# Selective scan: the decay factors go to four PSUM banks, the C broadcasts to one, the projections of the second half to one

### Which function is being tuned?

```python
def _L1_attn_a_ref(x, norm_scale, in_w, in_b, conv_w, conv_b, xproj_w, dt_w, dt_b, A_log, D, out_w, out_b):
    xn = x * rsqrt(mean(x * x, -1) + EPS) * norm_scale
    hidden, gate = split(xn @ in_w + in_b, 2)
    conv = silu(sum(conv_w[k] * xp[:, k:k + Tlen, :] for k in range(4)) + conv_b)   # xp: hidden, padded
    ts, Bm, Cm = split(conv @ xproj_w)                # 64, 16, 16 columns
    delta = softplus(ts @ dt_w + dt_b)
    A = -exp(A_log)
    def step(state, inp):                             # lax.scan over the steps
        h_t, d_t, g_t, B_t, C_t = inp
        dA = exp(A[None, :, :] * d_t[:, :, None])
        new = dA * state + d_t[:, :, None] * B_t[:, None, :] * h_t[:, :, None]
        y = einsum('bin,bn->bi', new, C_t) + D * h_t
        return (new, y * silu(g_t))
    ...
    return ssm @ out_w + out_b
```

### What was edited?

`da` is no longer in SBUF: ScalarE writes it into four PSUM banks (a ring of four units, two states) and the scan reads it there. To free the banks, C has one bank in place of three, the projections of the second half share one bank in place of two (those of the first half keep two), and the norm's transposes of the second half use the bank that the first half's use. TensorE and ScalarE run one state ahead in place of three. The pieces beside the states are placed anew, `dt` and `g` in two pieces each, `bc` behind `dt`. The arithmetic is the same. In the remaining hunks `PROD[k]` becomes `PROD[c][k]` and `RESULT` becomes `RESULT[c]`.

```diff
@@ -230,7 +230,7 @@
         ssm_buffers(REGION_B, REGION_C, ("sel", [96, SSM_N, P], BF16), ("cw", [P, SSM_K, 2 * P], FP32), ("cv0", half, FP32), ("gs0", half, FP32),
                     ("uz", half, FP32), ("ts", [SSM_R, W], FP32), ("r", [96, W], FP32), ("v0", [96, W], FP32), ("bc", [96, 2, W], BF16),
                     ("negA", [P, 2, SSM_N], FP32), ("ms", [P, SUP], FP32), ("ms2", [P, SUP], FP32))
-        ssm_buffers(REGION_C, REGION_D, ("bs", [P, 2, 2, W], FP32), ("dbu", [P, 6, W], FP32), ("da", [P, 8, W], FP32), ("yb", half, FP32))
+        ssm_buffers(REGION_C, REGION_D, ("bs", [P, 2, 2, W], FP32), ("dbu", [P, 6, W], FP32), ("yb", half, FP32))
         ssm_buffers(REGION_D, None, ("xT", [P, SSM_K - 1 + NT], FP32), ("zr", half, FP32), ("ez", half, FP32), ("lz", half, FP32))
         ssm_sel, ssm_cw = ssm["sel"], ssm["cw"]
         for n in ("cv", "gs", "delta", "du"):
...
@@ -1529,13 +1529,14 @@
-        YBANK, CBANK, TURN_BANK, PROD = banks[0:2], banks[2:5], banks[5], banks[6:8]
-        RESULT = PROD[0]
-        UNITS, ST_RING, SC_RING, DBU_RING, DA_RING, C_RING, HALVES = 2 * SSM_N, 4, 6, 6, 8, 3, NSUP
+        YBANK, CBANK, DABANK = banks[0:2], banks[2:3], banks[3:7]
+        PROD = (banks[6:8], (banks[7], banks[7]))
+        RESULT = (banks[7], banks[6])
+        UNITS, ST_RING, SC_RING, DBU_RING, DA_RING, C_RING, HALVES = 2 * SSM_N, 4, 6, 6, 4, 1, NSUP
         GROUP, GROUPS = 2, SSM_N // 2
-        PRODUCTS = (("c0", "c1", "g0", "g1", "ts", "bc", "dt0", "dt1"), ("c0", "c1", "ts", "bc", "dt0", "dt1", "g0", "g1"))
+        PRODUCTS = (("c0", "c1", "g0", "g1", "ts", "bc", "dt0", "dt1"), ("c0", "c1", "ts", "dt0", "dt1", "bc", "g0", "g1"))
         def turned(c):
             return (1 + len(PRODUCTS[0])) * c
@@ -1546,11 +1547,11 @@
         SSM_BESIDE = {
-            "tensor": ([("norm", 1, -1), ("c0a", 1, 0), ("c0b", 1, 0), ("c1a", 1, 1), ("c1b", 1, 2), ("ts", 1, 5), ("bc", 1, 6), ("dt", 1, 8)],
-                       [("g", 1, 1), ("result", 0, 4), ("open", 1, 7), ("open", 3, 9), ("open", 7, 12)]),
-            "scalar": ([("xn", 1, -3), ("norm", 1, -1), ("c0", 1, 3), ("c1", 1, 5), ("silu0", 1, 5), ("ts", 1, 7), ("bc", 1, 8), ("dt", 1, 10), ("exp", 1, 10), ("mid", 1, 11), ("ln", 1, 11)],
-                       [("g", 1, 3), ("open", 1, 8), ("open", 2, 9), ("silu1", 1, 10), ("open", 4, 11), ("open", 7, 14)]),
-            "vector": ([("rest", 1, 9), ("low", 1, 13), ("sum", 1, 13), ("du", 1, 13)],
+            "tensor": ([("norm", 1, -1), ("c0a", 1, 0), ("c0b", 1, 1), ("c1a", 1, 2), ("c1b", 1, 3), ("ts", 1, 5), ("dt0", 1, 6), ("dt1", 1, 7), ("bc", 1, 8)],
+                       [("g0", 1, 1), ("g1", 1, 2), ("result", 0, 4), ("open", 1, 7), ("open", 3, 9), ("open", 7, 12)]),
+            "scalar": ([("xn", 1, -1), ("norm", 1, -1), ("c0", 1, 2), ("c1", 1, 4), ("silu0", 1, 4), ("ts", 1, 6), ("dt0", 1, 7), ("dt1", 1, 8), ("exp", 1, 8), ("ln", 1, 9), ("bc", 1, 9), ("mid", 1, 11)],
+                       [("g0", 1, 2), ("g1", 1, 3), ("open", 1, 8), ("open", 2, 9), ("silu1", 1, 10), ("open", 4, 11), ("open", 7, 14)]),
+            "vector": ([("rest", 1, 10), ("low", 1, 12), ("sum", 1, 12), ("du", 1, 12)],
                        [("result", 0, 6), ("open", 0, 6), ("open", 4, 10), ("open", 5, 12), ("open", 6, 13)]),
             "gpsimd": ([("bias", 0, 13)],
                        [("y0", 0, 2), ("y1", 0, 3), ("open", 0, 7), ("open", 2, 10)])}
...
@@ -1664,7 +1665,7 @@
                         e.wait_ge(s_last, n + 1 - ST_RING // 2)
                     elif c and n == 0:
                         e.wait_ge(s_last, SSM_N)
-                    V.tensor_tensor_scan(D["st"][:, u % ST_RING, :], D["da"][:, u % DA_RING, :], D["dbu"][:, u % DBU_RING, :],
+                    V.tensor_tensor_scan(D["st"][:, u % ST_RING, :], DABANK[u % DA_RING][:, :], D["dbu"][:, u % DBU_RING, :],
                                          D["last"][:, 2 * n + blk:2 * n + blk + 1] if c % 2 else 0.0,
                                          ALU.mult, ALU.add).then_inc(s_scan, 1)
                 if n == 1 and c:
...
                     if c == 1:
                         before = D["xT"][:, W:W + SSM_K - 1]
                         S.activation(before, before, ACT.Copy, scale=seam[:, 0:1]).then_inc(s_seam, 1)
-                elif what == "g":
-                    for k in range(2):
+                elif what in ("g", "g0", "g1"):
+                    for k in range(2) if what == "g" else (int(what[1]),):
                         ready(product(c, "g0") + k)
-                        S.activation(D["gs"][c % 2][:, k, :], PROD[k][:, :], ACT.Identity, bias=ssm_in_b[:, 2 + k:3 + k]).then_inc(s_evac, 1)
+                        S.activation(D["gs"][c % 2][:, k, :], PROD[c][k][:, :], ACT.Identity, bias=ssm_in_b[:, 2 + k:3 + k]).then_inc(s_evac, 1)
                 elif what in ("c0", "c1"):
                     k = int(what[1])
                     ready(product(c, what))
                     at = SSM_K - 1
                     for v in range(at):
-                        S.activation(D["cv"][c % 2][:, k, v:v + 1], PROD[k][:, v:v + 1], ACT.Identity,
+                        S.activation(D["cv"][c % 2][:, k, v:v + 1], PROD[c][k][:, v:v + 1], ACT.Identity,
                                      bias=(ssm_seam_cb if c % 2 else ssm_cb)[:, k, v:v + 1])
...
@@ -1829,7 +1830,7 @@
                         e.wait_ge(s_delta, 2 * c + blk + 1)
                     if u >= DA_RING:
                         e.wait_ge(s_scan, u + 1 - DA_RING)
-                    S.activation(D["da"][:, u % DA_RING, :], D["delta"][c % 2][:, blk, :], ACT.Exp,
+                    S.activation(DABANK[u % DA_RING][:, :], D["delta"][c % 2][:, blk, :], ACT.Exp,
                                  scale=D["negA"][:, blk, n:n + 1]).then_inc(s_da, 1)
             def back(c, n):
@@ -1842,7 +1843,7 @@
                 prep(*ahead[1:])
                 return
             e.sem_inc(xT_ready, NSUP)
-            ssm_order("scalar", prep, opening, 3, front, back)
+            ssm_order("scalar", prep, opening, 1, front, back)
         def ssm_tensor(e, ln0, opening, ahead=None):
             D = ssm
...
-                    ln_tensor(e, c + ln0, TURN_BANK if c else MISC)
+                    ln_tensor(e, c + ln0, MISC)
                     e.sem_inc(s_prod, 1)
...
-                        e.wait_ge(s_evac, product(c, f"c{k}") - 1)
+                        e.wait_ge(s_evac, product(c, f"c{k}") - (0 if c else 1))
                     for tap in taps:
-                        last = T.matmul(PROD[k][:, :], ssm_cw[:, tap, k * P:(k + 1) * P], xT(tap), start=(tap == 0), stop=(tap == SSM_K - 1))
+                        last = T.matmul(PROD[c][k][:, :], ssm_cw[:, tap, k * P:(k + 1) * P], xT(tap), start=(tap == 0), stop=(tap == SSM_K - 1))
                     if taps[-1] == SSM_K - 1:
                         last.then_inc(s_prod, 1)
                     return
-                if what == "dt":
+                if what[0] == "d":
                     e.wait_ge(s_evac, product(c, "ts") + 1)
-                for blk in range(2):
+                for blk in (int(what[-1]),) if what[-1] in "01" else range(2):
                     name = what if what in PRODUCTS[c] else what + str(blk)
-                    if name == what and blk:
+                    if name in ("ts", "bc") and blk:
                         break
                     at = product(c, name)
-                    e.wait_ge(s_evac, at - 1)
-                    if what == "g":
-                        last = T.matmul(PROD[blk][:, :], ssm_in_w[:, (2 + blk) * P:(3 + blk) * P], xT(SSM_K - 1), start=True, stop=True)
+                    e.wait_ge(s_evac, at - (0 if c else 1))
+                    if name[0] == "g":
+                        last = T.matmul(PROD[c][blk][:, :], ssm_in_w[:, (2 + blk) * P:(3 + blk) * P], xT(SSM_K - 1), start=True, stop=True)
                     elif what == "ts":
                         e.wait_ge(s_silu, c * 2 + 1)
                         for k in range(2):
-                            last = T.matmul(PROD[0][0:SSM_R, :], ssm_xproj[:, k, 0:SSM_R], D["cv"][c % 2][:, k, :],
+                            last = T.matmul(PROD[c][0][0:SSM_R, :], ssm_xproj[:, k, 0:SSM_R], D["cv"][c % 2][:, k, :],
                                             start=(k == 0), stop=(k == 1))
                     elif what == "bc":
                         for k in range(2):
-                            last = T.matmul(PROD[1][0:96, :], ssm_xbc[:, k, :], D["cv"][c % 2][:, k, :], start=(k == 0), stop=(k == 1))
+                            last = T.matmul(PROD[c][1][0:96, :], ssm_xbc[:, k, :], D["cv"][c % 2][:, k, :], start=(k == 0), stop=(k == 1))
                     else:
-                        last = T.matmul(PROD[blk][:, :], ssm_dt_w[:, blk * P:(blk + 1) * P], D["ts"][:, :], start=True, stop=True)
+                        last = T.matmul(PROD[c][blk][:, :], ssm_dt_w[:, blk * P:(blk + 1) * P], D["ts"][:, :], start=True, stop=True)
```

(28 more changed lines are left out.)

### What did one profiled run look like?

The page is one execution under the profiler, slowest core; times in us unless marked ns, Lnnn a source line. Parts: engine busy times, 40 slices in busy tenths (PEclk is TensorE's granted clock), DMA queues, the critical chain, the costliest instruction groups (busy, mean ns, idle before and its releaser), DMA issues. The chain is left out here.

```text
span 671.0 us, 6420 instructions; the slowest of 8 cores (665.7 to 671.0 us)
## 1 busy us (share of the span) xinstructions
PE 477.7 (71%) x1785; PEld 306.7 (46%) x1785; DVE 462.9 (69%) x1023; ACT 297.5 (44%) x503; POOL 321.3 (48%) x258
## 2 busy tenths in 40 slices
PE   0656979989466899997286643757577895696376
PEld 0344767767125677763132211233145673343254
DVE  4258788874424657743899999999966874846455
ACT  0454655436201576648636534336206454322234
POOL 1141565655351356733797787859503462100115
PEclk9986999989656799999599986797778796755579
DMA  7560423220010433310221011101003210000031
GB/s 158 119 158 14 151 78 82 87 87 16 2 31 0 126 102 122 104 58 2 67 91 63 33 63 40 54 31 64 0 3 107 86 57 2 0 1 0 0 96 46
DMA packets 35831, 40.32 MB, mean 60 GB/s; under 512 B 14239, under 2 KB 21660, under 8 KB 35796
## 3 DMA queue, kind: packets, MB, share of 16 engines
q1 hardware_dynamic: 35796, 39.92, 19.9%
HBM read 39.27 MB, written 0.64 MB: 59 GB/s over the span
## 5 line engine op out<-in xcount | busy, mean ns | idle before, releaser
L929 POOL TENSOR_TENSOR mlp_hl<-mlp_h,mlp_hh 128x512 fp32r<-128x512 f32 x95 | 122.4, 1290 | 123.1 <-ACT mlp_hh L873 122.3
L1736 POOL TENSOR_TENSOR ssm_dbu<-ssm_du,ssm_bs 128x512 f32<-128x512 f32 x64 | 116.4, 1844 | 19.0 <-DVE ssm_st L1667 14.9
L945 PE MATMUL bank<-mlp_xh,f_hi 128*128 128x512 f32 x182 | 81.3, 447 | 9.2 <-DVE mlp_h L806 4.3
L873 ACT ACTIVATE mlp_hh<-mlp_h 128x512 fp32r<-128x512 f32 x95 | 59.9, 631 | 58.1 <-PE bank L947 43.6
L1929 PE MATMUL bank<-ssm_sc,ident 128*128 128x512 f32 x128 | 74.3, 713 | 4.3 <-DVE ssm_y L1655 4.3
L794 DVE SCALAR_TENSOR_TENSOR bank<-bank,bu_sb,mlp_sil 128x512 f32<-128x512 f32 x64 | 48.4, 757 | 41.0 <-ACT mlp_sil L885 38.1
L946 PE MATMUL bank<-mlp_xl,f_hi 128*128 128x512 f32 x182 | 75.6, 415 | 0.0
L947 PE MATMUL bank<-mlp_xh,f_lo 128*128 128x512 f32 x182 | 75.4, 414 | 0.0
L806 DVE TENSOR_TENSOR mlp_h<-bank,mlp_wb 128x512 f32<-128x512 f32 x88 | 60.8, 691 | 8.5 <-DMA mlp_wb<-mlp_rows 2.7
L1832 ACT ACTIVATE ssm_da<-ssm_delta,ssm_negA 128x512 f32<-128x512 f32 x64 | 44.0, 716 | 45.6 <-DVE ssm_st L1667 29.9
L885 ACT ACTIVATE mlp_sil<-bank,bg_sb 128x512 f32<-128x512 f32 x64 | 43.8, 684 | 32.5 <-PE bank L947 32.4
(11 more groups left out here) (444 smaller groups left out, 917.2 us busy)
## 6 DMA issues: line engine op xcount, KB each, us to landing
mlp_wb<-mlp_rows SPq DMA_DIRECT2D x128, 128.0 KB, 2.9
ssm_bs<-ssm_rows SPq DMA_DIRECT2D x16, 512.0 KB, 3.7
mlp_wb<-mlp_rows SPq DMA_DIRECT2D x24, 256.0 KB, 3.3
st<-in_L_ffn_w SPq DMA_DIRECT2D x3, 512.0 KB, 5.8
st<-in_L_ffn_Wg SPq DMA_DIRECT2D x2, 512.0 KB, 8.6
st<-in_L_ffn_Wu SPq DMA_DIRECT2D x2, 512.0 KB, 10.7
st<-in_L_ffn_Wd SPq DMA_DIRECT2D x2, 512.0 KB, 7.8
X<-in_L_attn_a_x SPq DMA_DIRECT2D x1, 512.0 KB, 4.4
```

What stands on the lines that cost most here:

```text
L873: nc.scalar.activation(D["hh"][:, b, :], D["h"][:, b, :], ACT.Copy).then_inc(m_hh, 1)
L929: nc.gpsimd.tensor_tensor(D["hl"][:, b, :], D["h"][:, b, :], D["hh"][:, b, :].bitcast(FP32), ALU.subtract).then_inc(m_hl, 1)
L945: nc.tensor.matmul(dst, weights(k, q, 0), hi, start=start, stop=False)
L1736: G.tensor_tensor(D["dbu"][:, u % DBU_RING, :], D["du"][c % 2][:, blk, :], D["bs"][:, g % 2, n % GROUP, :], ALU.mult).then_inc(s_dbu, 1)
```

### How fast was the old version?

| what | value |
|---|---|
| times of three runs, us | 680.63, 671.89, 682.49 (median 680.63) |
| span of the profiled execution, us | 671.0 (cores: 665.7 to 671.0) |
| granted TensorE clock, mean of the profiled core | 0.833 |
| DVE busy, 340 to 480 us | 139.5 of 140 us |
| PE / ACT / POOL busy, 340 to 480 us | 87.7 / 63.2 / 112.2 us |

### What was expected?

VectorE was taken to bound the kernel where the change acts. 30 us gained less 8 given back is 22 us off 680.6 or 671.9, giving 650 to 659; predicted 654 us, range 641 to 667.

### Faster or slower?

Run time went down by 4.3%.

| | before | after |
|---|---|---|
| median of four runs, us | 676.96 (671.89 to 682.49) | 646.21 (644.81 to 648.23) |
| ratio, 95% interval | | 0.957 (0.951 to 0.963) |
| span of the profiled execution, us | 671.0 | 645.8 |
| from the first scan to the end of the last product with C, us | 328.8 to 492.8: 164.1 | 330.2 to 468.9: 138.7 |
| the rest of the span behind it, us | 178.2 | 176.9 |

The kernel is 4.3% faster. The ratio is taken over the fast executions alone, which leaves out the 682.49 us, more than 1.5% above the fastest of the kernel before. Thirteen later executions of the kernel before have a median of 673.45 us (672.1 to 686.4); against that, the 646.21 us are 0.960.

What follows compares the result with a forecast made beforehand.

Steps and rivals of the forecast that it cites:

- main step: VectorE's scans in the selective scan: reading da from PSUM, each takes about its undisturbed 1.23 us throughout, despite GpSimd.
- 30 us were forecast for the scans: VectorE's 64 scans take 79 us instead of 109, nearly all of the 30 us gained lying on the path.
- 8 us were forecast to be given back: Selective-scan stage: TensorE's pace 4 us, ScalarE's Silu 3 us and the projection bank 1 us reduce the gain.
- Silu with its table loads: ScalarE, only one state ahead: Silu with table loads of 1.28 us each holds back a scan per half, together 3 us.
- The single projection bank: Projections beside the states: having only one bank for them costs about 1 us.
- TensorE was to set the pace: Low-clock stretches: TensorE with its single C bank limits states to about 4.2 us; over some eight states, 4 us.
- The rival: Engines chained at about 4.8 us a state, or PSUM scan slow: 680 or 690 us; within 2% 0.10, slower 0.03.

### Why was the prediction right, and which terms of its sum were not?

**The cause.** The forecast was 654 us, within 641 to 667, and 646.2 us were measured. Its main step was that a scan which reads its decay factors from PSUM would take its undisturbed 1.23 us throughout, because only two-input instructions of VectorE from SBUF contend with GpSimd. That is what happened, and it is the main cause of the measured 4.3%: the 64 scans average 1208 ns in the first half and 1269 ns in the second instead of 1727 and 1757, busy for 76.7 us in all (37.4 + 39.3) instead of 109.0. Four runs, with the decay factors in either memory and GpSimd at work or not, show it apart from all else. With the decay factors put back in SBUF and everything else left as changed, the kernel took 1.000 (0.998 to 1.002) of the time before. With that and GpSimd nearly idle (8 of 512 columns of each product after the sixth) the median scan was 1210 and 1268 ns and the kernel took 651.5 us in one run. With the decay factors in PSUM the kernel took 646.2 us with GpSimd at work and 647.8 us, in one run, with GpSimd nearly idle.

This agrees with the Trainium skill, SBUF — State Buffer, Who interferes with whom: it says there that VectorE and GpSimd share one pair of ports, which whoever issues first holds for a whole instruction, and that a VectorE instruction with at most one SBUF input, outside the two-port performance modes, does not contend with GpSimd. The trace agrees in size as well: the longest scan before, 2283 ns, is the shortest, 1190 ns, and 1093 ns more, somewhat less than one undisturbed dbu (1258 ns). With the decay factors in SBUF a GpSimd product of only 8 columns takes 561 ns on average, and 202 ns with them in PSUM.

**The size of the gain.** 30 us were forecast for the scans (109 less 64 x 1.23 = 79); the busy sums give 109.0 - 76.7 = 32.3, a little more. The 1.23 us was half of a pair of scans of the second half (2.45 us), whose start value comes from a tensor; a pair of the first half takes 2.33 us. Beside that, other two-input instructions of VectorE shortened, a term the sum did not have: the four additions for the softplus went from 1192 to 688 ns on average, and the four differences behind them from 926 to 692 ns, together 3 us. The additions of the second half run while GpSimd waits for a scan (387.3 to 394.6 us), where before it was at work. With the decay factors back in SBUF the additions took 1190 ns on average again, but the differences 691 ns, so the 0.9 us of the differences came of how one of them happened to meet an instruction of GpSimd and are no effect of the banks.

**The price.** 8 us were forecast to be given back; VectorE's new waits are 10.2 us on the profiled core (6.8 for ScalarE, 3.4 for TensorE) and 5.6 to 10.0 us on the others. The size is near, partly by luck, for the make-up is not:

- Silu with its table loads was to hold back a scan in both halves, 3 us in all. In the first half it cost 4.04 us at one state, in the second nothing. The loads are only part of it: ScalarE first stood idle for 2.88 us until TensorE had finished the convolution. TensorE was late because a state with a quarter of the convolution takes it 3.65 us at the high clock, a little more than VectorE's undisturbed 3.4 us, so that it worked without a gap and never caught up; this is read from the trace and no run isolates it. That its first sum ran at the low clock (3.62 us for the four matmuls) made no difference to this wait: on the cores that delayed VectorE at once by 0 to 1.4 us, and the wait was 4.04 or 4.05 us on each. With Copy in place of that Silu and no table loads, the wait fell to 1.34 us.
- The single projection bank was to cost 1 us. Through the convolution TensorE never stood idle for it; of its share later on no run tells.
- A further 2.51 us, ahead of state 10 of the first half (counted from 0), were not forecast at all. There ScalarE stood idle for 2.16 us until TensorE had finished a projection, and had the first steps of the softplus on it to do ahead of the decay factors.
- TensorE was to set the pace at 4.2 us a state where its clock is low, over some eight states, 4 us. It held VectorE back at four states in all, 3.4 us on the profiled core, and two of these (0.98 and 0.88 us), with 2.0 of the 2.51 us above, are a consequence of the wait for the Silu: VectorE waited 4.04 us, TensorE stood idle 3.42 us for it, the granted clock fell from 1.00 to 0.61 over the next 8 us (its lower level is 1.2 GHz, the upper one 2.4 GHz), the same sum over a state took 3.62 us instead of 1.88, and the projections behind it came late. On one core the clock stayed at 1.00 in that stretch after the same idle time, the sum took 1.88 us, the wait of 2.51 us was 0.52 us, and those of 0.98 and 0.88 us were missing; on the other seven the clock was 0.50 to 0.85. Without the two loads, 2.6 us of ScalarE's time, it stayed at 1.00 on all eight, and the whole stage was 5.6 us shorter by the medians of the cores (131.6 us against 137.2). The profiled cores differ by 8.1 us, but 1.2 of these are at states that the loads do not touch. By the times the kernel took 641.6 us in one run, 4.6 us less.

**The sum.** 32.3 + 3 - 10.2 = 25.1 us by these terms; on the profiled core the stage is 25.4 us shorter, and the profiled execution 25.2 us. By the median of the cores the stage is 26.9 us shorter (164.1 less 137.2).

**Why the time lies below the forecast's middle.** 654 us was reckoned from 671.9 to 680.6 us less 22. On the profiled core the stage saved 3 us more than that, 2 of them in the scans and 3 in the other instructions, less 2 for the larger waits. The rest is in what it was taken off: the middle of the two times, 676.3 us, is 2.8 us above the median of thirteen later executions of the kernel before, 673.45 us. From that, less the 26.9 us of the cores' median, come 646.6 us.

**The other side.** The rival was that the short lead and the single banks would chain the engines at about 4.8 us a state, or that a scan from PSUM is slow. Undisturbed states after take 3.4 us from scan to scan in the first half and 3.5 us in the second, and the scan from PSUM is as short as the shortest from SBUF. With scans from SBUF the same short lead cost VectorE 0.5 us.

### What carries over to other kernels?

When VectorE is the limit and GpSimd works beside it, compare the shortest and the longest of the same instruction: if it has two SBUF inputs and the two differ by about one GpSimd instruction, moving one input to PSUM can be worth what the mean lies above the shortest, times the count (here that is 33 us, and 32 us came), and an instruction that already reads a bank is the control in the same trace. Such a move is paid in banks, and so in how far the other engines can run ahead; price that lead against the new, shorter period and not the old one. And look for the one long wait: where TensorE stands idle for it, the clock can fall, as it did here on seven of eight cores, and the wait returns as several smaller ones further on. Read the other cores too: the slowest one alone made 8.1 us of a loss that is 5.6 us by their medians.

### What did the runs show that was not expected?

- A scan whose start value comes from a tensor (`ssm_last`) takes some 60 ns more than one that starts from a constant: shortest 1251 against 1190 ns from SBUF, 1256 against 1189 ns from PSUM.
- The undisturbed scan of 512 columns takes 1.19 us where an undisturbed product of the same shape, also from SBUF, takes 0.69 us. The Trainium skill, DVE: opcode table, instruction layouts, handler registers and perf-mode slots, Datapath and trigger behaviour, says that the scan's program runs at half throughput. The trace agrees in direction: the whole instruction takes 1.7 times as long here.
- ScalarE's Exp of 128x512 took 682 ns into a bank and 716 ns into SBUF, 2 us less over 64.
- 2.6 us of table loads on an engine that is busy for less than half of the span cost the stage 5.6 us by the medians of the cores.
- After the same idle time of 3.42 us TensorE's granted clock over the next 8 us was 0.61 on one core and 1.00 on another of the same execution.
